# Loads and stores of one queue put into other steps of a frame: a cross-attention and mixture-of-experts kernel on one Trainium2 core

## The chip, the cores and the metric

The kernel runs on one core of a Trainium2 chip. The metric is device microseconds of one execution, lower is better. The engines are named as in the profile: PE is TensorE (PEld its weight loads), DVE is VectorE, ACT is ScalarE, POOL is GpSimd, SP is SyncE, which here does nothing but issue DMAs. SPq is SP's issuing sequencer.

## What is computed

For 128 sequences of 64 tokens of width 128: cross-attention of the tokens (queries) to a context and to themselves (64 + 64 keys) with 16 heads of 64 columns and a mask on the context keys, a residual sum, then a feed-forward part with 8 routed experts of which each token takes 2, one shared expert, and a second residual sum. All in float32.

```python
x = x + xattn(ctx_1024, layernorm(x), mask, ...)
#   k, v from concat(layer_norm(ctx), layer_norm(latents)); softmax(q k^T * scale + mask) v; @ Wo
x = x + ffn(layernorm(x), ...)
#   scores = sigmoid(xt @ gate_w); top 2, normalised -> dense [T, 8]
#   h = silu(xt @ w1) * (xt @ w3); routed = sum_e dense * (h @ w2); shared = silu(xt @ ws1) * (xt @ ws3) @ ws2
```

## The kernel before

**Groups and frames.** Four sequences (256 tokens) are a group, and there are NG = 32 groups. The program of each engine is written out as frames i = -2 to 34, and each frame as eight steps k = 0 to 7. A step treats one half of the heads of one sequence, counted e = 8 i + k over the whole program. A frame works on several groups at once: the scores of group i, the projection of group i - 1, the experts of group i - 2, the output of group i - 3. Each engine has its own order, written by hand, and they meet by semaphores alone.

**The way of the attention probabilities.** This chain runs through all engines and the DMA queue once in every step:

- PE multiplies keys and queries (L874), DVE adds the mask and takes the maximum (L672), ACT takes the exponential (L558), POOL divides by the sum (L454), DVE transposes in blocks of 32 (L687, `probsT`).
- SP's `store_probs(e - 1)` (L328) writes the 256 KB tile to DRAM, and one step later `load_probs(e - 2)` (L335) reads it back in another order with four DMAs of 64 KB into `pT`. The load waits until its store has landed.
- PE uses `pT` two steps after the load, at the head of step k, for tile e - 4 (L861). ACT and DVE then split that result in two parts (L528 and L717, `cT_hi` and `cT_lo`).

So `pT` that is loaded in step k is multiplied in step k + 2: the load of step 1 is for PE's step 3, that of step 7 for PE's step 1 of the next frame.

**The rest of SP's queue.** SP issues its DMAs one after another, in order, and waits on semaphores in between. Behind the store and the load of a step stand, in some steps, the other transfers of a frame:

- `kv_raw` (`load_kv`, L296 and L298): context and tokens of a later group, read by DVE at L758 in step 2. `mask_raw` (`load_mask`, L304): read by DVE in step 3.
- `x_res` (L359): the residual input, read by DVE at L727 in step 7. `out` (`store_out`, L379): the finished group.
- `gates_dram` (L369): the routing weights of a group, transposed in blocks of 32 (`g_denseT`, the last of twelve small DVE steps in steps 2 to 4), written to DRAM with four DMAs of 2 KB. `gates` (L351): the same weights read back, each spread over 64 partitions, with two DMAs of 256 KB. POOL multiplies them into `h` at L463 in steps 2 and 3, and PE uses that `h` at L822 in steps 6 and 7.

**PE in a step.** After L861 and L874 come a chunk of the queries (L816 to L818), parts of the projection (the same lines, `cT_hi`, `cT_lo`) and, in steps 1 to 5, one tile of the experts (the same lines, `x2T_hi`, `w_hi`), to which ACT applies a tanh (L513) and DVE a product (L701, L705).

Of the kernel before, what the change touches and what calls it, by code (L numbers as in the profile page):

```python
# [5 lines left out]
def xattn_moe_ffn_kernel(nc, x, ctx, mask, ln_m_w, ln_m_b, ln_l_w, ln_l_b, Wq, Wk, Wv, Wo,  # L6
# [7 lines left out]
    P = 128  # L14
# [4 lines left out]
    E, _, FH = w1.shape  # L19
# [4 lines left out]
    NG = B // GB  # L24
# [3 lines left out]
    NT = E * FH // P  # L28
    TT = GT // P
    QUAD = 32  # L30

    es = ExitStack()
    with es:
        def sb(name, shape, dt=fp32):
            return es.enter_context(nc.sbuf_tensor(name, shape, dt))

        def sem(name):
            return es.enter_context(nc.semaphore(name))
# [65 lines left out]
        gates = sb("gates", [P, NT, GT])  # L104
        gates_dram = nc.dram_tensor("gates_dram", [E, GT], fp32, kind="Internal").ap()
# [78 lines left out]
        gates_stored = sem("gates_stored")  # L184
        gates_loaded = sem("gates_loaded")
# [4 lines left out]
        h_routed_done = sem("h_routed_done")  # L190
# [16 lines left out]
        def after(eng, semaphore, count):  # L207

            if not isinstance(count, int) or count > 0:
                eng.wait_ge(semaphore, count)  # L210

        def frames(eng, frame, first=-2):


            for i in range(first, NG + 3):
                frame(i // 2, i % 2)

        def has(j, c, first, last):

            return not isinstance(j, int) or first <= 2 * j + c <= last  # L220
# [6 lines left out]
        def has_half(s):  # L227

            return 0 <= s < HALVES * NG
# [61 lines left out]
        @block.sync  # L291
        def _(sp):
            def load_kv(j, c):
                g, par = 2 * j + c, c % 2
                after(sp, kv_step, KV_STEPS * (g - 2) + 3)
                sp.dma_start(kv_raw[par][0:S, :, :], ctx[bass.ds(GB * g, GB), :, :].rearrange("b s d -> s b d")  # L296
                             ).then_inc(kv_loaded[par], 16)
                sp.dma_start(kv_raw[par][S:P, :, :], x[bass.ds(GB * g, GB), :, :].rearrange("b s d -> s b d")  # L298
                             ).then_inc(kv_loaded[par], 16)

            def load_mask(j, c):
                g, par = 2 * j + c, c % 2
                after(sp, mask_ready, g - 1)
                sp.dma_start(mask_raw[par][:, :, :], mask[bass.ds(GB * g, GB), :].partition_broadcast(P)  # L304
                             ).then_inc(mask_loaded[par], 16)

            for dst, src in ((wq_raw, Wq), (wk_raw, Wk)):
                sp.dma_start(dst[:, :], src).then_inc(wqk_loaded, 16)
            load_kv(0, 0)
            for dst, m, l in ((ln_w_bc, ln_m_w, ln_l_w), (ln_b_bc, ln_m_b, ln_l_b)):  # L310
                sp.dma_start(dst[0:S, :], m.partition_broadcast(S)).then_inc(ln_w_loaded, 16)
                sp.dma_start(dst[S:P, :], l.partition_broadcast(S)).then_inc(ln_w_loaded, 16)

            load_mask(0, 0)
            for n, (w, ws) in enumerate(((w1, ws1), (w3, ws3))):
                stage = w13_stage[n]
                sp.dma_start(stage[:, 0:NT * P].rearrange("p (e f) -> p e f", e=E),
                             w.rearrange("e d f -> d e f")).then_inc(ffn_w_loaded, 16)
                sp.dma_start(stage[:, NT * P:HT * P], ws).then_inc(ffn_w_loaded, 16)
            sp.dma_start(w2_sb[:, 0:NT, :], w2.rearrange("(i e) f d -> (e f) i d", e=2)).then_inc(ffn_w_loaded, 16)  # L320
            sp.dma_start(w2_sb[:, NT, :], ws2).then_inc(ffn_w_loaded, 16)
            sp.dma_start(gate_sb[:, :], gate_w).then_inc(ffn_w_loaded, 16)

            def store_probs(s):
                n = s % 3
                sp.wait_ge(probsT_ready, s + 1)
                after(sp, pT_loaded[n], 64 * (s // 3))
                sp.dma_start(probsT_dram[n], probsT[s % 2][:, :]).then_inc(probsT_stored[n], 16)  # L328

            def load_probs(s):  # L330
                n = s % 3
                sp.wait_ge(probsT_stored[n], 16 * (s // 3 + 1))
                after(sp, C_in_psum, s - 2)
                for c in range(P // QUAD):
                    sp.dma_start(pT[n][QUAD * c:QUAD * (c + 1), :].rearrange("k (a f) -> k a f", a=P // QUAD),  # L335
                                 probsT_dram[n].rearrange("(a k) (c f) -> c k a f", a=P // QUAD, c=P // QUAD)[c]
                                 ).then_inc(pT_loaded[n], 16)

            def frame(j, p):
                i = 2 * j + p  # L340
                for k in range(HALVES):
                    e = HALVES * i + k
                    if has_half(e - 1):
                        store_probs(e - 1)
                    if has_half(e - 2):
                        load_probs(e - 2)
                    if k == 0 and has(j, p, 3, NG + 1):
                        sp.wait_ge(gates_stored, 64 * (i - 2))
                        after(sp, h_routed_done, NT * (i - 3))
                        for a in range(2):  # L350
                            sp.dma_start(gates[FH * a:FH * (a + 1), :, :],  # L351
                                         gates_dram.rearrange("(r a) t -> a r t", a=2)[a, :, :].partition_broadcast(FH)
                                         ).then_inc(gates_loaded, 16)
                    if k == 1 and has(j, p, -1, NG - 3):
                        load_mask(j, p + 2)
                    if k == 2 and has(j, p, 0, NG - 1):

                        after(sp, x1_step, 3 * (i - 2) + 1)
                        sp.dma_start(x_res[p][:, :, :],  # L359
                                     x.rearrange("b s d -> (b s) d")[bass.ds(GT * i, GT), :].rearrange("(t q) d -> q t d", q=P)  # L360
                                     ).then_inc(x_res_loaded[p], 16)
                    if k == 3 and has(j, p, 4, NG + 2):
                        store_out(i - 1)
                    if k in (5, 6) and has(j, p, 2, NG):

                        sp.wait_ge(gate_step, GATE_STEPS * (i - 1))
                        after(sp, gates_loaded, 32 * (i - 2))
                        for a in (0, 1) if k == 5 else (2, 3):
                            sp.dma_start(gates_dram.rearrange("e (t a q) -> e t a q", t=TT, a=P // QUAD)[:, :, a, :],  # L369
                                         g_denseT[QUAD * a:QUAD * a + E, :, :]).then_inc(gates_stored, 16)  # L370
                    if k == 7 and has(j, p, -2, NG - 4):
                        load_kv(j, p + 3)
                if i == NG + 2:
                    store_out(i)

            def store_out(i):

                after(sp, out_ready, i - 2)
                sp.dma_start(out.rearrange("b s d -> (b s) d")[bass.ds(GT * (i - 3), GT), :].rearrange("(t q) d -> q t d", q=P),  # L379
                             out_sb[(i - 1) % 2][:, :, :]).then_inc(out_stored[(i - 1) % 2], 16)  # L380

            frames(sp, frame)
            for n in range(2):
                sp.wait_ge(out_stored[n], 16 * (NG // 2))
# [603 lines left out]
```

## Time and profile before

| | |
|---|---|
| time, median of 3 runs | 1119.97 us (1118.87 to 1121.49) |
| the profiled execution | 1118.87 us, span 1117.1 us |
| PE busy | 1076.3 us, 96% of the span |
| DVE / ACT / POOL busy | 928.3 (83%) / 789.0 (71%) / 617.0 us (55%) |
| granted clock of TensorE, mean | 0.991 |
| DMA engines | mean 158 GB/s, 176.81 MB |

The span runs from the first instruction of the program to the last; the execution's own time has 1.8 us more around it. PE is busy nearly all the time, but a share of busy time does not say which engine waits for which. In the chain of work that ended last, PE has 61% of the span, SP's issuing 14%, the DMAs 9% and DVE 8%. Matmul ends are modelled, so starts are the safer numbers on PE.

### The profile page before, as it was taken

What the parts mean: (1) busy time and instruction counts of PE and PEld (TensorE: products, weight loads), DVE (VectorE), ACT (ScalarE), POOL (GpSimd) and SP (SyncE); (2) the same over time, 40 slices, a digit from 0 to 9 for tenths busy, and PEclk for the clock granted to TensorE, in tenths of its full rate; (3) what the DMA queues carried; (4) which work ended last, traced back from release to release, by engine and by line L of the source; (5) the groups of instructions that cost most, each with busy time, mean ns of one, the idle gap of its engine ahead of it and who ended that gap; (6) DMA issues with size and microseconds to landing.
All of it is one profiled execution on the core that took longest, in us unless ns stands there. A gap on an engine that the chain in (4) does not pass through costs nothing.

```text
span 1117.1 us, 28209 instructions
## 1 busy us (share of the span) xinstructions
PE 1076.3 (96%) x7720; PEld 939.3 (84%) x7720; DVE 928.3 (83%) x4095; ACT 789.0 (71%) x2924; POOL 617.0 (55%) x717
## 2 busy tenths in 40 slices
PE   6899999999999999999999999999999999999986
PEld 5688888888888888888888888888888888888765
DVE  3878988888988888988888888888898888888856
ACT  4777777767777776777776777777777777777631
POOL 5554655565656565655555556556565556554421
PEclk9999999999999999999999999999999999999989
DMA  5454555555565545555555655555555554555541
GB/s 153 128 175 152 171 171 166 153 155 162 168 176 171 160 146 167 171 171 165 157 155 159 172 170 169 168 156 158 165 168 171 174 153 153 163 168 160 158 121 34
DMA packets 248717, 176.81 MB, mean 158 GB/s; under 512 B 29424, under 2 KB 215408, under 8 KB 248560
## 3 DMA queue, kind: packets, MB, share of 16 engines
q1 hardware_dynamic: 247376, 173.96, 52.6%
q8 instruction: 62, 1.02, 0.4%
q10 hardware_dynamic: 1184, 1.05, 0.3%
q14 instruction: 95, 0.78, 0.3%
HBM read 103.35 MB, written 71.56 MB: 157 GB/s over the span
## 4 chain that ended last, share of the span: by engine, by line
PE 61%; SPq 14%; DMA 9%; DVE 8%; issue 5%; ACT 2%; POOL 0%; DVEq 0%; POOLq 0%; ACTq 0%
PE bank L861 14%; PE bank L874 12%; PE bank L816 9%; PE bank L818 9%; PE bank L817 9%; SPq L335 8%; DMA pT<-probsT_dram 8%; PE bank L822 5%; SPq L328 2%; SPq L351 2%; DVE probsT L687 2%; DVE logits L672 1%; SPq L369 1%; ACT cT_hi L528 1%; ACT probs L558 1%
## 5 line engine op out<-in xcount | busy, mean ns | idle before, releaser
L454 POOL TENSOR_TENSOR probs<-probs,rdenom 128x512 f32<-128x512 f32 x256 | 266.7, 1042 | 339.8 <-DVE rdenom L681 335.4
L558 ACT ACTIVATE probs<-logits,neg_max 128x128 f32<-128x128 f32 x1024 | 398.8, 396 | 0.9 <-DVE neg_max L672 0.9
L874 PEld LDWEIGHTS bank<-kvT,tT 128*128 128x128 f32 x2048 | 268.9, 192 | 120.5 <-issue 102.2
L861 PE MATMUL bank<-pT,kv_f 128*128 128x512 f32 x512 | 267.5, 604 | 16.5 <-DMA pT<-probsT_dram 16.0
L874 PE MATMUL bank<-kvT,tT 128*128 128x128 f32 x2048 | 270.5, 275 | 0.0
L672 DVE CUSTOM_DVE_ANT_0 logits<-bank,mask_add 128x128 f32<-128x128 f32 x1024 | 232.5, 282 | 6.1 <-PE bank L874 5.9
L717 DVE TENSOR_TENSOR cT_lo<-bank,cT_hi 128x512 fp32r<-128x512 f32 x256 | 175.1, 684 | 60.5 <-ACT cT_hi L528 60.5
L528 ACT CAST cT_hi<-bank 128x512 fp32r<-128x512 f32 x256 | 150.1, 586 | 94.7 <-PE bank L861 94.6
L558 ACT ACTIVATION_READ_ACCUMULATOR probs<-logits,neg_max 128x1 f32 x1024 | 197.7, 193 | 0.0
L513 ACT ACTIVATE h_tanh<-bank 128x256 f32<-128x256 f32 x160 | 61.6, 385 | 179.1 <-PE bank L818 176.7
L687 DVE STREAM_TRANSPOSE probsT<-probs 128x512 f32<-128x512 f32 x256 | 175.9, 687 | 0.5 <-issue 0.5
L816 PE MATMUL bank<-latT_hi,MV_hi 128*128 128x256 f32 x512 | 166.9, 326 | 3.1 <-DVE latT_lo L746 1.5
L520 ACT COPY tT<-bank 128x512 f32<-128x512 f32 x256 | 147.3, 576 | 5.0 <-PE bank L818 4.8
L816 PE MATMUL bank<-cT_hi,MV_hi 128*128 128x256 f32 x512 | 147.3, 288 | 0.5 <-DVE cT_lo L717 0.5
L817 PE MATMUL bank<-cT_lo,MV_hi 128*128 128x256 f32 x512 | 145.4, 284 | 0.0
L818 PE MATMUL bank<-cT_hi,MV_lo 128*128 128x256 f32 x512 | 145.1, 283 | 0.0
L818 PE MATMUL bank<-latT_hi,MV_lo 128*128 128x256 f32 x512 | 144.8, 283 | 0.0
L817 PE MATMUL bank<-latT_lo,MV_hi 128*128 128x256 f32 x512 | 144.5, 282 | 0.0
L463 POOL TENSOR_TENSOR h<-h,gates 128x256 f32<-128x256 f32 x124 | 90.1, 749 | 39.9 <-DMA gates<-gates_dram 39.9
L816 PEld LDWEIGHTS bank<-latT_hi,MV_hi 128*128 128x128 f32 x512 | 97.8, 191 | 4.1 <-DVE latT_lo L746 1.7
L816 PEld LDWEIGHTS bank<-cT_hi,MV_hi 128*128 128x128 f32 x512 | 97.0, 189 | 2.3 <-DVE cT_lo L717 1.6
L817 PEld LDWEIGHTS bank<-latT_lo,MV_hi 128*128 128x128 f32 x512 | 98.5, 192 | 0.0
(102 smaller groups left out, 1986.1 us busy)
## 6 DMA issues: line engine op xcount, KB each, us to landing
probsT_dram<-probsT SPq DMA_DIRECT2D x256, 256.0 KB, 2.2
pT<-probsT_dram SPq DMA_DIRECT2D x1024, 64.0 KB, 2.2
gates<-gates_dram SPq DMA_DIRECT2D x62, 256.0 KB, 4.2
kv_raw<-in_ctx SPq DMA_DIRECT2D x32, 128.0 KB, 2.8
kv_raw<-in_x SPq DMA_DIRECT2D x32, 128.0 KB, 2.9
mask_raw<-in_mask_BxS_ik SPq DMA_DIRECT2D x32, 128.0 KB, 3.7
x_res<-in_x SPq DMA_DIRECT2D x32, 128.0 KB, 2.6
out<-out_sb SPq DMA_DIRECT2D x32, 128.0 KB, 2.1
```

The lines of the kernel that those rows point to most:

```text
L454: nc.gpsimd.tensor_tensor(by_pair, by_pair, rdenom[n][:, :].unsqueeze(2).unsqueeze(3).broadcast_to([P, PAIRS, P // QUAD, QUAD]), ALU.mult) ...
L520: nc.scalar.copy(tT[:, :, 2 * c:2 * c + 2, :].rearrange("p b h q -> p h b q"), query_bank(c, e - 1)[:, :].rearrange("p (h b q) -> p h b q" ...
L528: nc.scalar.copy(cT_hi[g % 2][:, kl % 4, kl // 4, :], C_ps[c % 2][:, :]).then_inc(cT_hi_ready, 1)
L558: nc.scalar.activation(probs[c % 4][:, :, r, :], logits[c % 2][:, r, :].rearrange("p (c k) -> p c k", k=QUAD), ACT.Exp, bias=neg_max[c % 2 ...
L672: nc.vector.tensor_tensor_reduce(out=logits[c % 2][:, r, :], in0=S_ps[c % 2][:, P * r:P * (r + 1)], in1=mask_add[g % 2][:, kl % 4, :], sca ...
L687: nc.vector.transpose(probsT[c % 2][:, :], probs[c % 4][:, :, :, :].rearrange("p c r k -> p (c r k)")).then_inc(probsT_ready, 1)
L717: nc.vector.tensor_tensor(cT_lo[g % 2][:, kl % 4, kl // 4, :], C_ps[c % 2][:, :], cT_hi[g % 2][:, kl % 4, kl // 4, :].bitcast(fp32), ALU.s ...
L816: nc.tensor.matmul(dst, w_hi, m_hi, start=first, stop=False)
L817: nc.tensor.matmul(dst, w_hi, m_lo, start=False, stop=False)
L818: return nc.tensor.matmul(dst, w_lo, m_hi, start=False, stop=last)
L861: nc.tensor.matmul(C_ps[c % 2][:, :], kv_f[g % 3][:, kl % 4, :], pT[c % 3][:, :], start=True, stop=True).then_inc(C_in_psum, 1)
L874: last = nc.tensor.matmul(S_ps[c % 2][:, P * r:P * (r + 1)], tT[:, kl % 4, hd:hd + 2, :], kvT[g % 2][:, kl % 4, :], start=True, stop=True)
```

## The change

Only the order of SP's queue changes. No transfer, no buffer and no count is added or removed, and the other engines' programs are the same. Per frame:

| transfer | step before | step after |
|---|---|---|
| `kv_raw` of a later group, 2 DMAs | 7 of the frame before | 0 |
| `mask_raw`, 1 DMA | 1 | 0 |
| `out`, 1 DMA | 3 | 0 |
| `x_res`, 1 DMA | 2 | 1 |
| `gates_dram`, 4 DMAs | two in 5, two in 6 | all in 5 |
| `gates`, 2 DMAs | 0 of the next frame | 6 |

```diff
-                    if k == 0 and has(j, p, 3, NG + 1):
-                        sp.wait_ge(gates_stored, 64 * (i - 2))
-                        after(sp, h_routed_done, NT * (i - 3))
+                    if k == 0 and has(j, p, -1, NG - 3):
+                        load_kv(j, p + 2)
+                        load_mask(j, p + 2)
+                    if k == 0 and has(j, p, 4, NG + 2):
+                        store_out(i - 1)
+                    if k == 1 and has(j, p, 0, NG - 1):
+
+                        after(sp, x1_step, 3 * (i - 2) + 1)
+                        sp.dma_start(x_res[p][:, :, :],
...
+                    if k == 5 and has(j, p, 2, NG):
+
+                        sp.wait_ge(gate_step, GATE_STEPS * (i - 1))
+                        after(sp, gates_loaded, 32 * (i - 2))
+                        for a in range(P // QUAD):
+                            sp.dma_start(gates_dram.rearrange("e (t a q) -> e t a q", t=TT, a=P // QUAD)[:, :, a, :],
+                                         g_denseT[QUAD * a:QUAD * a + E, :, :]).then_inc(gates_stored, 16)
+                    if k == 6 and has(j, p, 2, NG):
+                        sp.wait_ge(gates_stored, 64 * (i - 1))
+                        after(sp, h_routed_done, NT * (i - 2))
                         for a in range(2):
                             sp.dma_start(gates[FH * a:FH * (a + 1), :, :],
                                          gates_dram.rearrange("(r a) t -> a r t", a=2)[a, :, :].partition_broadcast(FH)
                                          ).then_inc(gates_loaded, 16)
-                    if k == 1 and has(j, p, -1, NG - 3):
-                        load_mask(j, p + 2)
-                    if k == 2 and has(j, p, 0, NG - 1):
...
-                    if k == 3 and has(j, p, 4, NG + 2):
-                        store_out(i - 1)
-                    if k in (5, 6) and has(j, p, 2, NG):
...
-                    if k == 7 and has(j, p, -2, NG - 4):
-                        load_kv(j, p + 3)
```

SP's queue from the probability load of step 5 to the end of step 7, in one frame before (`probsT_dram` is the store of a step, `pT` its four loads):

```order
L335 DMA pT0<-probsT_dram0 32x4x128 x4
L369 DMA gates_dram<-g_denseT 16x1x32 x2
L328 DMA probsT_dram2<-probsT1 128x512
L335 DMA pT1<-probsT_dram1 32x4x128 x4
L369 DMA gates_dram<-g_denseT 16x1x32 x2
L328 DMA probsT_dram0<-probsT0 128x512
L335 DMA pT2<-probsT_dram2 32x4x128 x4
L296 DMA kv_raw1<-in_ctx_1024 64x4x128
L298 DMA kv_raw1<-in_x 64x4x128
```

The same piece of the changed kernel, where L363 is the store of the gates and L369 their load:

```order
L335 DMA pT0<-probsT_dram0 32x4x128 x4
L363 DMA gates_dram<-g_denseT 16x1x32 x4
L328 DMA probsT_dram2<-probsT1 128x512
L335 DMA pT1<-probsT_dram1 32x4x128 x4
L369 DMA gates<-gates_dram 64x4x256 x2
L328 DMA probsT_dram0<-probsT0 128x512
L335 DMA pT2<-probsT_dram2 32x4x128 x4
```

Four small stores now stand ahead of step 6, the large gates loads stand between steps 6 and 7, and nothing follows the loads of step 7.

Steps 0 and 1 that follow, in the frame before the change:

```order
L328 DMA probsT_dram1<-probsT1 128x512
L335 DMA pT0<-probsT_dram0 32x4x128 x4
L351 DMA gates<-gates_dram 64x4x256 x2
L328 DMA probsT_dram2<-probsT0 128x512
L335 DMA pT1<-probsT_dram1 32x4x128 x4
L304 DMA mask_raw0<-in_mask_BxS2_ik0 128x256
```

And the same two steps of the changed kernel:

```order
L328 DMA probsT_dram1<-probsT1 128x512
L335 DMA pT0<-probsT_dram0 32x4x128 x4
L296 DMA kv_raw1<-in_ctx_1024 64x4x128
L298 DMA kv_raw1<-in_x 64x4x128
L304 DMA mask_raw1<-in_mask_BxS2_ik0 128x256
L378 DMA out_0<-out_sb1 128x2x128
L328 DMA probsT_dram2<-probsT0 128x512
L335 DMA pT1<-probsT_dram1 32x4x128 x4
L355 DMA x_res1<-in_x 128x2x128
```

The two gates loads between steps 0 and 1 have given way to four transfers of 128 KB each.

## Rows read from the trace of the kernel before

**Rows 1.** The page, busy time, share of the span, instructions: PE.

```profile
PE 1076.3 (96%) x7720; PEld 939.3 (84%) x7720; DVE 928.3 (83%) x4095; ACT 789.0 (71%) x2924; POOL 617.0 (55%) x717
```

**Rows 2.** All waits: who waited for whom, us in total, times, longest.

```profile
POOL h L463 <- DMA gates<-gates_dram: 39.9, 31, 6.7
...
PE bank L861 <- DMA pT<-probsT_dram: 16.0, 22, 2.8
```

**Rows 3.** Timeline of SP: start, us, what it issued. One frame and the one before.

```profile
517.40 1.25 SPq L351 DMA_DIRECT2D gates<-gates_dram  x2
...
521.31 0.43 SPq L304 DMA_DIRECT2D mask_raw<-in_mask_BxS_ik  x1
...
534.72 0.34 SPq L328 DMA_DIRECT2D probsT_dram<-probsT  x1
...
537.11 1.46 SPq L369 DMA_DIRECT2D gates_dram<-g_denseT  x2
538.66 0.38 SPq L328 DMA_DIRECT2D probsT_dram<-probsT  x1
...
542.55 0.38 SPq L328 DMA_DIRECT2D probsT_dram<-probsT  x1
543.03 1.82 SPq L335 DMA_DIRECT2D pT<-probsT_dram  x4
544.89 0.64 SPq L296 DMA_DIRECT2D kv_raw<-in_ctx  x1
...
547.46 0.34 SPq L328 DMA_DIRECT2D probsT_dram<-probsT  x1
547.92 2.00 SPq L335 DMA_DIRECT2D pT<-probsT_dram  x4
550.03 1.24 SPq L351 DMA_DIRECT2D gates<-gates_dram  x2
551.36 0.55 SPq L328 DMA_DIRECT2D probsT_dram<-probsT  x1
552.01 1.95 SPq L335 DMA_DIRECT2D pT<-probsT_dram  x4
```

**Rows 4.** Timeline of PE: L861 in steps 1, 1, 3, 7, 1, 3, 1.

```profile
116.04 1.13 PE L861 MATMUL bank<-pT,kv_f 128*128 128x512 f32 x2
...
515.51 1.02 PE L861 MATMUL bank<-pT,kv_f 128*128 128x512 f32 x2
...
524.29 0.70 PE L861 MATMUL bank<-pT,kv_f 128*128 128x512 f32 x1
...
542.42 0.59 PE L861 MATMUL bank<-pT,kv_f 128*128 128x512 f32 x1
...
548.52 0.59 PE L861 MATMUL bank<-pT,kv_f 128*128 128x512 f32 x1
...
557.57 0.70 PE L861 MATMUL bank<-pT,kv_f 128*128 128x512 f32 x1 [0.38 <-DMA pT<-probsT_dram]
...
1013.39 0.59 PE L861 MATMUL bank<-pT,kv_f 128*128 128x512 f32 x1
```

**Rows 5.** Line L335, issue to landing, in 539 to 541, 543 to 544.9, 551.9 to 554.

```profile
DMA to landing us min/median/max: 2.0/2.0/2.0
...
DMA to landing us min/median/max: 2.0/2.2/2.3
...
DMA to landing us min/median/max: 3.4/3.8/4.0
```

**Rows 6.** Timelines of ACT and DVE at PE's step 1, first expert tile.

```profile
520.35 0.39 ACT L513 ACTIVATE h_tanh<-bank 128x256 f32<-128x256 f32 x1 [0.50 <-PE bank L818]
...
520.77 0.42 DVE L701 SCALAR_TENSOR_TENSOR h_silu<-h_tanh,bank 128x256 f32<-128x256 f32 x1
```

**Rows 7.** Timeline of SP near the end: four gate stores, then their load.

```profile
1091.98 2.94 SPq L369 DMA_DIRECT2D gates_dram<-g_denseT  x4
1095.98 1.27 SPq L351 DMA_DIRECT2D gates<-gates_dram  x2
```

More of the change, by code:

```diff
@@ L346, in frame @@
                         load_probs(e - 2)
-                    if k == 0 and has(j, p, 3, NG + 1):
-                        sp.wait_ge(gates_stored, 64 * (i - 2))
-                        after(sp, h_routed_done, NT * (i - 3))
+                    if k == 0 and has(j, p, -1, NG - 3):
[6 more added lines that the diff above has]
+                        sp.dma_start(x_res[p][:, :, :],
+                                     x.rearrange("b s d -> (b s) d")[bass.ds(GT * i, GT), :].rearrange("(t q) d -> q t d", q=P)
+                                     ).then_inc(x_res_loaded[p], 16)
+                    if k == 5 and has(j, p, 2, NG):
[7 more added lines that the diff above has]
+                        after(sp, h_routed_done, NT * (i - 2))
                         for a in range(2):
@@ L353, in frame @@
                                          ).then_inc(gates_loaded, 16)
-                    if k == 1 and has(j, p, -1, NG - 3):
-                        load_mask(j, p + 2)
-                    if k == 2 and has(j, p, 0, NG - 1):
[L358 to L361, printed above, removed]
-                    if k == 3 and has(j, p, 4, NG + 2):
-                        store_out(i - 1)
-                    if k in (5, 6) and has(j, p, 2, NG):
[L366 to L370, printed above, removed]
-                    if k == 7 and has(j, p, -2, NG - 4):
-                        load_kv(j, p + 3)
                 if i == NG + 2:
```

## The prediction

> **What bounds the kernel now.** I read four views in this order. The page first: PE is busy 96% of the span [rows 1], so what little it waits is the only thing a reordered queue can give back, and every new wait of PE is time lost. The waits next: PE's largest wait on another unit is L861 for `pT`, 16.0 us in 22 places [rows 2]. Then the timeline of PE, which says where in a frame that is: in steady frames nearly all of it stands in step 3, as at 557.57, where PE was idle 0.38 us [rows 4]; in the frame before, PE began step 3 at 524.29 without a wait of that size. In step 1 it found its `pT` already there (515.51 and 548.52). Last the timeline of SP, to see why step 3 is late: between the loads of step 0 (547.92) and those of step 1 (552.01) stand two large gates loads [rows 3]. They cost twice. SP needs 1.24 us to issue them, and what is issued behind them lands late: the loads of step 7 land 2.2 us after issue, those of step 1 behind the gates 3.8 us after it [rows 5].
>
> The length of a frame is read from L861 of step 1, from 116.04 to 1013.39 over 27 frames [rows 4]: 897.35 / 27 = 33.24 us.
>
> **The change, part by part.** Call the store of step k S(k) and its four loads L(k).
>
> *The gates loads leave step 0.* They take their two costs with them, so the wait of PE's step 3 can go. It is worth at most the 16.0 us in all [rows 2], of which the start and the end of the kernel hold a part. POOL's wait of 39.9 us for `gates` goes too [rows 2], but POOL is busy 55% and no wait of PE of any size hangs on it, so I count nothing.
>
> *They arrive in step 6, ahead of S(7) and L(7).* This is the term that decides. Today's chain there, from rows 3 to 5: S(5) at 534.72, S(6) at 538.66, S(7) at 542.55, L(7) from 543.03, last of four issued near 544.42 and landed 2.2 us later near 546.7; PE wants them at 548.52. The slack is 1.8 us. SP stands still nowhere between S(5) and the end of L(7): each row begins 0.05 to 0.1 us after the last ended, so whatever is put in shifts the rest in full.
>
> The new chain. First, two more gate stores in step 5. Two take 1.46 us [rows 3] and four take 2.94 us [rows 7], so S(6) moves by 1.48 us from 538.66 to 540.14. S(6) and L(6) then take what S(6) and its loads took before, 0.38 + 1.82 us and two gaps of 0.1 us, and the gates load is at 542.54. That is 7.82 us after S(5). It has to wait for the gates store to land: in rows 7 the load began at 1095.98, about 1.7 us after the last of four stores was issued near 1094.25; here the last store is issued near 539.3, so it has landed by 541.1 and nothing is waited for. From the start of the gates load, the sequence gates, S, L is word for word the one that stands in steps 0 and 1 today. From the gates load to the moment at which PE begins with the last of these loads it takes 524.29 - 517.40 = 6.89 us in one frame and 557.57 - 550.03 = 7.54 us in the next [rows 3, 4]; I take the middle, 7.21 us. So L(7) is there at 542.54 + 7.21 = 549.75, and PE wants it at 548.52: it is 1.2 us late where it was 1.8 us early.
>
> *Is such a delay caught up?* S(5) of a frame comes 534.72 - 515.51 = 19.21 us after PE's step 1 of the same frame [rows 3, 4]. If it hangs on PE's step 1, there is a loop, step 1 of PE to S(5) to L(7) to the next step 1, and its length is 19.21 + 7.82 + 7.21 = 34.24 us, 1.00 us above today's 33.24. If it does not, PE catches up part of it. ACT and DVE decide for the loop [rows 6]: the first expert tile of a frame, which PE makes at the end of step 1, is waited for by ACT for 0.50 us (520.35), and DVE takes it up at 520.77, 0.03 us after ACT's tanh ends. So PE's step 1 is what ACT and DVE wait for there, and a later step 1 moves them by the same amount. The low bound, with no such link at all: S(5) then hangs on step 7 of PE in the frame before. An estimate from rows 4: PE needs 548.52 - 542.42 = 6.10 us from step 7 to step 1 and, with a frame of some 32.8 us once the waits of step 3 are gone, 26.7 us from step 1 to step 7. S(5) is 6.10 + 19.21 = 25.3 us after that step 7, and 15.03 us more bring the next `pT`: 67.0 us for two frames, 33.5 us for one, 0.3 us above today. The high bound adds that each stall of SP now counts and the slower landing always holds (7.54): 34.24 + 0.33, 1.3 us above today. I take the loop, 1.00 us, because it has almost no slack there [rows 6].
>
> *How many frames.* The gates loads stand in 31 frames (i = 2 to 32), and the last has no probabilities behind it. That leaves 30 frames: 30 x 1.00 = 30 us; bounds 30 x 0.3 = 9 us and 30 x 1.3 = 39 us.
>
> *Step 0 receives `kv_raw`, `mask_raw` and `out`.* Issue: 2 x 0.64 us for `kv_raw`, 0.43 us for `mask_raw` [rows 3], and as much for `out`, of the same 128 KB, with gaps of 0.05, some 2.3 us, against 1.24 us for the gates; L(1) is issued about 1 us later. They are 512 KB, as the gates are, but spread over a longer issue, so the landing of L(1) moves by between nothing and 1.4 us. PE's step 3, however, is now 1.0 us or more later by the wait in step 1 and wants L(1) no sooner. So this costs nothing beside the loop, and would cost up to 1 us in a frame without it. Also L(0) now waits for S(7), whose landing is slow behind the gates as that of S(1) is today; some 0.4 us, hidden in the same way. Consumers: `kv_raw` is issued a step later, near 550, and read by DVE at the end of step 2, some 5 us on; `mask_raw`, `x_res` and `out` come earlier than before. All four: 0, with 0 to 0.3 us a frame as bounds.
>
> *L(6) for PE's step 0.* Moved by 1.48 us; it landed 2.0 us after issue [rows 5], near 542.5, and PE wants it near 545. It stays ahead by about 1 us. 0.
>
> **Two rules weighed.** Rows 5 show loads behind two small gate stores landing after 2.0 us, no slower than others. The Trainium skill ("DMA: Bandwidth & Descriptors", Specifications) says that pieces under 512 B make the DMA engine read and rewrite, which would make four such stores in a row a burden of their own on L(6). By that rule the loss would be greater than forecast; the trace does not bear it out for two. The same page ("Two DMAs through the same engine are not ordered") says that transfers of one queue start in their order, by which a load has to stand behind a large one wherever that is put, and the 3.8 against 2.2 us agree.
>
> **Sum.** Against the profiled execution of 1118.87 us, 30 us more give 1148.9 us. The runs' median is 1.1 us above that execution, so 1150 us for the median, 2.7% slower.
>
> **Rivals.**
>
> - *The delay is caught up in part.* DVE's work between steps 1 and 5 hangs on its own backlog and not on PE's step 1. For it: DVE is busy 83% and runs without long idle times there. Against it: the two rows of ACT and DVE [rows 6]. It gives 9 to 18 us more: about 1133 us.
> - *The other side: the gates are hidden in step 6.* If L(7) behind the gates lands no later than PE wants it, step 3's wait disappears and nothing takes its place. The price is the 1.8 us slack at L(7): it decides as long as the shift of 1.48 us for the two stores, 1.34 us for the gates' issue and 1.6 us for the slower landing, 3.0 us less what overlaps when S(7) would have waited anyway, stays under 1.8 us. For it: nothing large is issued ahead of step 6, so the queue may be emptier than ahead of step 1. Against it: it would have to save 1.2 us out of 7.2. It gives 0.28 us a frame over 30 frames, 8 us less: 1112 us.
> - *The two collisions cancel.* L(7) is late by about what L(1) was. A frame keeps its 33.24 us: 1120 us. It needs 1.0 us less than the new chain.
> - *Both collisions bite.* Step 0 with its four transfers makes step 3 late even against a later PE, 0.3 us a frame on top: 1159 us.
>
> **Chances.** The loop as forecast, 1140 to 1156: 0.55. Both collisions or more stalls, above 1156: 0.14. Caught up in part, 1123 to 1140: 0.15. Cancelled, within 2.2 us: 0.05. Hidden, faster: 0.11. A change of less than 0.2%, about 2.2 us, can't be told from none here. So slower 0.84, same 0.05, faster 0.11. The range of 8 in 10 leaves the faster cases out and some of the top: 1128 to 1162 us.
>
> **What would show it.** In the profile of the changed kernel, L861's wait for `pT` stands in step 1 of a frame, 1 to 1.5 us in nearly every one, some 35 to 45 us in all, and has gone from step 3. S(6) begins 5.4 us after S(5). The loads of step 7 land 3.4 us or more after issue, those of step 1 in less. L861 of step 1 comes every 34.2 us. POOL waits for `gates` no more. I am wrong if the loads of step 7 land in 2.2 us with the gates ahead, if SP waits for the gates store in step 6, if S(5) stays put while PE's step 1 moves, or if step 3 still waits.

## The result and the profile after

The changed kernel takes 1155.95 us in the median of 4 runs (1153.74 to 1157.98), the kernel before 1120.73 us in the runs beside it. The ratio is 1.0305, with a 95% interval of 1.0271 to 1.0340: 35 us slower, where 30 were forecast. The profiled execution has a span of 1152.1 us against 1117.1, 35.0 us more.

The waits of the changed kernel (who waited for whom, us in total, times, longest; its L860 is L861 of before, and L369 now the gates load) answer to [rows 2]:

```profile
PE bank L860 <- DMA pT<-probsT_dram: 43.9, 42, 3.1
...
POOL h L462 <- DMA gates<-gates_dram: 2.6, 2, 2.4
```

PE's wait for `pT` has grown from 16.0 to 43.9 us. POOL's wait for the gates has gone from 39.9 to 2.6 us, and nothing came of that. The page's chain of work that ended last no longer runs mostly through PE, which had 61% of it before:

```profile
SPq 26%; PE 24%; DVE 21%; DMA 11%; issue 11%; ACT 5%; POOL 0%; DVEq 0%; POOLq 0%; ACTq 0%
```

Where in a frame PE waits is told by the timeline of PE: L860 of step 1 in the third frame, in two neighbouring frames of the middle and in frame 30. It answers to [rows 4].

```profile
117.60 0.70 PE L860 MATMUL bank<-pT,kv_f 128*128 128x512 f32 x1 [1.10 <-DMA pT<-probsT_dram]
...
531.12 0.70 PE L860 MATMUL bank<-pT,kv_f 128*128 128x512 f32 x1 [0.70 <-DMA pT<-probsT_dram]
...
565.11 0.70 PE L860 MATMUL bank<-pT,kv_f 128*128 128x512 f32 x1 [0.87 <-DMA pT<-probsT_dram]
...
1046.09 0.70 PE L860 MATMUL bank<-pT,kv_f 128*128 128x512 f32 x1 [1.40 <-DMA pT<-probsT_dram]
```

Each of these starts the moment its `pT` lands; before the change they did not wait. Over the 27 frames the step comes every (1046.09 - 117.60) / 27 = 34.39 us instead of 33.24. Those 27 frames hold 31.1 of the 35.0 us; 1.6 us had been lost by the first of these rows and 2.3 us come behind the last.

The timeline of SP for the frame between the two middle rows, which answers to [rows 3], and the landing of the loads of step 7 from line L335, which answers to [rows 5]:

```profile
550.33 0.34 SPq L328 DMA_DIRECT2D probsT_dram<-probsT  x1
550.77 1.82 SPq L335 DMA_DIRECT2D pT<-probsT_dram  x4
552.69 2.90 SPq L363 DMA_DIRECT2D gates_dram<-g_denseT  x4
555.69 0.38 SPq L328 DMA_DIRECT2D probsT_dram<-probsT  x1
556.17 1.83 SPq L335 DMA_DIRECT2D pT<-probsT_dram  x4
558.10 1.29 SPq L369 DMA_DIRECT2D gates<-gates_dram  x2
559.48 0.54 SPq L328 DMA_DIRECT2D probsT_dram<-probsT  x1
560.12 1.94 SPq L335 DMA_DIRECT2D pT<-probsT_dram  x4
...
DMA to landing us min/median/max: 3.1/3.4/3.5
```

From S(5) at 550.33 to L(7) SP never rests. Then the loads of step 7 take 3.4 us to land where they took 2.2, and PE, ready at 564.2, starts at 565.11. The loop is in these rows whole: PE's step 1 at 531.12, S(5) 19.21 us later, the gates load 7.77 us after that, PE's next step 1 7.01 us after that, 33.99 us together. In 23 of the 27 frames PE begins step 1 within 0.06 us of the landing of the last of L(7); in the other four L(7) was there 0.35 to 0.64 us before, and step 3 of the frame had waited 0.8 to 1.3 us.

### The profile page after: what moved, and what is told of

Read it like the earlier page. It is cut to its first block, busy times and chain, and to the rows that moved or that the text cites. A ratio compares the mean times of both kernels' runs of the same rounds, so it can differ in the third digit from the quotient of the medians.

```text
span 1152.1 us, 28179 instructions
## 1 busy us (share of the span) xinstructions
PE 1083.4 (94%) x7720; PEld 941.8 (82%) x7720; DVE 926.4 (80%) x4095; ACT 792.1 (69%) x2924; POOL 615.2 (53%) x717
## 3 DMA queue, kind: packets, MB, share of 16 engines
q8 instruction: 62, 1.02, 0.4%
## 4 chain that ended last, share of the span: by engine, by line
SPq 26%; PE 24%; DVE 21%; DMA 11%; issue 11%; ACT 5%; POOL 0%; DVEq 0%; POOLq 0%; ACTq 0%
SPq L335 13%; DMA pT<-probsT_dram 9%; SPq L363 6%; PE bank L860 5%; PE bank L873 4%; PE bank L815 4%; PE bank L817 3%; PE bank L816 3%; SPq L328 3%; DVE logits L671 3%; DVE probsT L686 3%; ACT probs L557 3%; SPq L369 3%; DVE h L704 2%; DVE g_eq L603 2%
## 5 line engine op out<-in xcount | busy, mean ns | idle before, releaser
L860 PE MATMUL bank<-pT,kv_f 128*128 128x512 f32 x512 | 269.3, 607 | 44.2 <-DMA pT<-probsT_dram 43.9
L860 PEld LDWEIGHTS bank<-pT,kv_f 128*128 128x128 f32 x512 | 78.3, 190 | 55.3 <-DMA pT<-probsT_dram 54.9
L816 PEld LDWEIGHTS bank<-cT_lo,MV_hi 128*128 128x128 f32 x512 | 97.5, 190 | 1.3 <-issue 1.3
```

What stands on the lines that cost most here:

```text
L816: nc.tensor.matmul(dst, w_hi, m_lo, start=False, stop=False)
L860: nc.tensor.matmul(C_ps[c % 2][:, :], kv_f[g % 3][:, kl % 4, :], pT[c % 3][:, :], start=True, stop=True).then_inc(C_in_psum, 1)
```

## The experiments

All are compared with the kernel before, run beside them on the same chip; where two experiments are set against each other, it is by their distances from the kernel before. S(k) and L(k) are the store and the four loads of step k, as in the prediction. "Frame" is the mean distance of PE's step 1 from frame 3 to frame 30 in the profiled execution, which was 33.24 us before and 34.39 after. PE's waits of one step are added up over frames 3 to 32 of its timeline.

**The gates part alone.** The kernel before with

```diff
-  if k == 0: wait for the store of the gates, load gates (2 DMAs)   # of the next frame
-  if k in (5, 6): store gates (2 + 2 DMAs)
+  if k == 5: store gates (4 DMAs)
+  if k == 6: wait for the store of the gates, load gates (2 DMAs)
   if k == 7: load_kv
```

> The kernel before with the gates part of the change alone: four gates_dram stores in step 5 and the gates loads in step 6, ahead of S(7) and L(7); kv_raw stays in step 7, mask_raw in 1, x_res in 2, out in 3. Theory (gates loads ahead of L(7) close the loop of PE step 1, S(5), L(7)): the whole loss is here, 1150 to 1157 us, L861 of step 1 every 34.0 to 34.4 us, wait for pT in step 1 and none in step 3. Rival (the step 0 bundle of kv_raw, mask_raw and out makes the loss): within 0.5% of before, 1115 to 1125 us.

Measured: 1161.32 us, ratio 1.038 (1.034 to 1.0419). The frame is 34.51 us. The waits and two of L861's rows in step 1:

```profile
PE bank L861 <- DMA pT<-probsT_dram: 48.8, 42, 4.5
...
120.62 0.70 PE L861 MATMUL bank<-pT,kv_f 128*128 128x512 f32 x1 [1.77 <-DMA pT<-probsT_dram]
...
1052.30 0.70 PE L861 MATMUL bank<-pT,kv_f 128*128 128x512 f32 x1 [1.19 <-DMA pT<-probsT_dram]
```

Step 1 holds 39.3 us of waits in 29 of 30 frames, step 3 none at all. So the whole loss is here, and 4 us above the upper end of what I expected. Why it is slower than the changed kernel stays open. With `kv_raw` still in step 7, S(0) begins behind it, 6.1 us after PE's step 7 on average instead of the 5.2 us of the changed kernel, but S(0) is not in the loop, and this was not tested by itself. Of the 8.6 us between the spans of the two profiled executions 3.2 lie in the 27 frames; 3.0 had been lost by frame 3, and the rest comes behind frame 30.

**The four stores alone.** The kernel before with

```diff
-  if k in (5, 6): for a in (0, 1) if k == 5 else (2, 3): store gates
+  if k == 5: for a in range(4): store gates
```

> The kernel before with only the four gates_dram stores put together in step 5. Theory: S(6) begins 5.4 us after S(5) instead of 3.9, L(6) still lands ahead of PE's step 0 by 0.8 us, S(7) begins where it did because step 6 has lost its two stores; no change, within 0.3% of before. Rival (the 1.5 us are part of the loss by themselves): 1.5 us a frame less what slack there is, 1135 us or more.

Measured: 1121.57 us, ratio 1.0015 (0.9997 to 1.0032), no change that can be told. The timeline of SP:

```profile
535.26 0.34 SPq L328 DMA_DIRECT2D probsT_dram<-probsT  x1
535.70 1.83 SPq L335 DMA_DIRECT2D pT<-probsT_dram  x4
537.63 2.89 SPq L369 DMA_DIRECT2D gates_dram<-g_denseT  x4
540.61 0.38 SPq L328 DMA_DIRECT2D probsT_dram<-probsT  x1
541.09 1.82 SPq L335 DMA_DIRECT2D pT<-probsT_dram  x4
543.01 0.38 SPq L328 DMA_DIRECT2D probsT_dram<-probsT  x1
```

S(6) is 5.35 us behind S(5), but S(7) is only 2.40 us behind S(6): 7.75 us in all, as it was with two and two (542.55 - 534.72 = 7.83 us [rows 3]). What the four stores do move is L(6), which PE takes in its step 0: step 0 has 4.8 us of waits in 10 frames here and 0.1 us before, while step 3 has 6.9 us where it had 9.7.

**The changed kernel with its gates loads one step later.**

```diff
-  if k == 6: wait for the store of the gates, load gates
+  if k == 7: wait for the store of the gates, load gates
```

> The changed kernel with the two gates loads one step later, in step 7 behind L(7) instead of ahead of S(7). All else as changed. Theory: L(7) lands 2.2 us after issue again and the loop is gone; what is left is the step 0 bundle, whose L(1) landed 15.6 us after PE's step 7 in the changed kernel against 14.9 before, which costs step 3 0.3 to 0.8 us a frame: 1125 to 1140 us, with the wait in step 3. If the bundle costs nothing: 1110 to 1120. Rival (any place of the gates loads costs the same since the traffic is the same): about 1150 us.

Measured: 1127.2 us, ratio 1.0078 (1.0047 to 1.0109). Moving the same two DMAs from ahead of S(7) to behind L(7) leaves 8 us over the kernel before, where there were 35: it gives back 27. The median landing of L(7) is 2.0 us after issue (frames 3 to 30), and was 3.4 in the changed kernel. The frame is 33.61 us; step 1 now has 2.3 us of waits, step 3 has 13.2 us in 18 frames and step 0 has 5.2 us in 9.

**The kernel before with both collisions taken out.**

```diff
-  if k == 0: load gates            # of the next frame
-  if k == 7: load_kv
+  if k == 3: load_kv
+  if k == 7: wait for the store of the gates, load gates
```

> The kernel before with the gates loads in step 7 behind L(7) and kv_raw in step 3; stores two and two, mask_raw, x_res and out as before. Theory: neither L(1) nor L(7) has a large transfer right ahead, PE's waits in steps 1 and 3 are both gone, the frame falls from 33.24 to 32.8 to 32.9 us: 1107 to 1114 us, up to 1% faster than before. Rival: S(0), now right behind the gates in the queue, lands late and L(1) waits for it, so step 3 stays late: 1120 us or more.

Measured: 1109.98 us, ratio 0.9917 (0.9894 to 0.9940): faster than both kernels. The frame is 32.95 us. L861 of step 1, the timeline of SP behind it, and the landing of L(1), which took 3.8 us in [rows 5]:

```profile
118.94 0.59 PE L861 MATMUL bank<-pT,kv_f 128*128 128x512 f32 x1
...
1008.61 0.59 PE L861 MATMUL bank<-pT,kv_f 128*128 128x512 f32 x1
...
544.15 1.29 SPq L370 DMA_DIRECT2D gates<-gates_dram  x2
546.57 0.35 SPq L328 DMA_DIRECT2D probsT_dram<-probsT  x1
547.35 1.76 SPq L335 DMA_DIRECT2D pT<-probsT_dram  x4
549.63 0.34 SPq L328 DMA_DIRECT2D probsT_dram<-probsT  x1
550.07 2.81 SPq L335 DMA_DIRECT2D pT<-probsT_dram  x4
...
DMA to landing us min/median/max: 2.0/2.7/3.2
```

One of the four issues of L(1) in these rows is a long one of 1.4 us (last section); over frames 3 to 30 the median landing of L(1) is 2.1 us, and was 3.6 before. The gates load uses the pause in which SP waits for DVE's transpose of step 0 (it ends at 545.44, S(0) begins at 546.57), so its issue costs nothing. PE waits 4.7 us in steps 0 to 3 over 30 frames.

**Issue without transfer.** The changed kernel, in which from the second group on each gates load brings 16 columns of 1024 instead of all. This leaves out most of the gates, so the outputs of later groups differ.

```diff
-  sp.dma_start(gates[FH * a:FH * (a + 1), :, :], ... [a, :, :] ...)
+  sp.dma_start(gates[FH * a:FH * (a + 1), 0:1, 0:16], ... [a, 0:1, 0:16] ...)   # i > 2
```

> The changed kernel with the two gates loads of step 6 still issued in place, but from the second group on with 16 of 1024 columns each (so the routing weights of later groups are stale and the output differs). The issue stays ahead of S(7), the transfer nearly goes. Theory (1.34 us of issue and 1.6 us of queueing both count, 1.8 us of slack against them): issue and the two early stores alone, 2.8 us, less what S(7) waited anyway, leave L(7) about 1 us late or less: L(7) lands 2.2 us after issue, S(7) to its landing 3.9 instead of 5.4 us, frame 33.2 to 33.4 us, 1117 to 1132 us. Rival (the place in SP's queue alone makes the loss): 1145 us or more.

Measured: 1133.14 us, ratio 1.0139 (1.0102 to 1.0176), 1 us above my range. The timeline of SP, and the landing of the loads between 540 and 556, L(5), L(6), L(7) and L(0) together:

```profile
547.14 1.15 SPq L374 DMA_DIRECT2D gates<-gates_dram  x2
548.40 0.52 SPq L328 DMA_DIRECT2D probsT_dram<-probsT  x1
549.02 1.84 SPq L335 DMA_DIRECT2D pT<-probsT_dram  x4
...
DMA to landing us min/median/max: 2.0/2.0/2.2
```

The issue is nearly as long as before (1.15 us), but the loads behind it land after 2.0 us. The kernel is 13 us over the kernel before instead of 35, so the 512 KB on their way are worth 22 of the 35 us. Of the 13 us that are left, 8 are there with the gates loads in step 7 too, so some 5 go to their place in SP's queue, hardly clear of the noise. The waits say the same: step 1 has 5.4 us in 5 frames, step 3 has 13.6 us in 15, as with the gates in step 7. The slack of 1.8 us at L(7) nearly covers the issue alone; it does not cover issue and slow landing together.

**Half a dose.** The changed kernel with one gates load in step 6 and the other in step 7.

```diff
-  if k == 6: for a in range(2): load gates half a
+  if k in (6, 7): for a in (k - 6,): load gates half a
```

> The changed kernel with one of its two gates loads in step 6, ahead of S(7), and the other in step 7, behind L(7). Theory: the loop gets shorter by one issue of 0.65 us and by about half of the queueing of 1.6 us, some 1.4 us out of 34.4, so it is at about the length of the other limits of a frame, 33.2 to 33.6 us: 1123 to 1137 us, between the changed kernel and the one with both in step 7. Rival (a load behind any 256 KB transfer is late in full): 1145 us or more.

Measured: 1136.63 us, ratio 1.0149 (1.0132 to 1.0166). With one transfer instead of two ahead of L(7) the kernel is 17 us over the kernel before, with two 35 and with none 8: two thirds of the way, and within the range. The step behind the range was not as expected, though. The last of L(7) lands 5.15 us after S(7) begins (mean of frames 3 to 30), against 5.44 with two transfers and 4.16 with none, so one transfer brings three quarters of the lateness and not half. More of the gain is the issue: S(7) is 3.39 us behind S(6) instead of 4.14.

**The bundle of step 0 by itself.** The changed kernel with its gates loads in step 7 and its gate stores two and two, as before. Against the fastest kernel above only `kv_raw`, `mask_raw` and `out` in step 0 and `x_res` in step 1 differ.

```diff
-  k == 1: load_mask    k == 2: x_res    k == 3: store_out, load_kv
+  k == 0: load_kv, load_mask, store_out    k == 1: x_res
```

> The changed kernel with the gates loads in step 7 behind L(7) and the gate stores two and two in steps 5 and 6 as before: against the kernel with gates in step 7 and kv_raw in step 3 (1110 us) only the step 0 bundle differs (kv_raw, mask_raw and out ahead of L(1), x_res in step 1). Theory: the bundle puts L(1) on PE's step 3 in most frames and costs 0.4 to 0.6 us a frame, 1122 to 1130 us; the four stores in step 5 cost nothing, so this is within 4 us of the same kernel with them in step 5 (1127 us). Rival (that kernel lost by its stores in step 5 and not by the bundle): 1108 to 1114 us.

Measured: 1127.13 us, ratio 1.0055 (1.0040 to 1.0069), 6 us over the kernel before, where the fastest kernel is 9 us below it. The bundle costs some 16 us, and the frame is 33.56 against 32.95 us; step 3 waits 16.5 us in 20 frames, and not at all in the fastest kernel. With the stores together in step 5 it was 8 us over the kernel before, no difference that can be told, so the stores are out of it here too. One frame of its SP, with L(1) at the end:

```profile
553.64 0.34 SPq L328 DMA_DIRECT2D probsT_dram<-probsT  x1
554.09 2.01 SPq L335 DMA_DIRECT2D pT<-probsT_dram  x4
556.15 0.61 SPq L296 DMA_DIRECT2D kv_raw<-in_ctx  x1
556.81 0.62 SPq L298 DMA_DIRECT2D kv_raw<-in_x  x1
557.47 0.60 SPq L304 DMA_DIRECT2D mask_raw<-in_mask_BxS_ik  x1
558.11 0.43 SPq L378 DMA_DIRECT2D out<-out_sb  x1
558.64 0.41 SPq L328 DMA_DIRECT2D probsT_dram<-probsT  x1
559.15 2.85 SPq L335 DMA_DIRECT2D pT<-probsT_dram  x4
```

L(1) begins 5.6 us after S(0) on average over frames 3 to 30, and 3.9 us after it in the fastest kernel.

**More issues ahead of the first frame.** The changed kernel with 26 extra DMAs of 4 KB, to see to what the long issues of SP belong (last section).

```diff
+  for n in range(26): sp.dma_start(spare[:, n, :], gate_w)   # before the frames
```

> The changed kernel with 26 more DMAs of 4 KB on SP's queue before the first frame, into a tile that nothing reads. In both profiles single issues of SP last 0.6 to 1.9 us longer than their median, at nearly the same places in the count of DMAs since the start (229, 313, 601, 1264). Theory: the places go by the count, so they stay near these numbers, which are 26 DMAs or half a frame earlier in the work, and the frames whose S(6) to S(7) lasts 4.7 us instead of 3.8 are other ones than 7 to 12 and 20 to 24; the time stays within 1% of the changed kernel's 1156 us. Rival (they belong to certain transfers): the same frames as before, numbers shifted by 26.

Measured: 1158.87 us, ratio 1.0343 (1.0321 to 1.0365). The time came out as expected, the theory fell and its rival held. Of the 33 long issues of the changed kernel behind its first 30 DMAs, 19 have one here within one place of their number with 26 added (numbers 710, 734 and 761 are 736, 760 and 787), and 2 within one place of the same number. S(6) to S(7) lasts over 4.2 us in frames 8 to 10 and 20 to 24, as it did there, where frame 7 had it too. Most long issues are tied to places in the work and not to the count of SP's DMAs.

## Why the prediction was right, and where its steps missed

- *What bounds the kernel, and the side.* Held. Before, PE's waits for `pT` stand in step 3 (9.7 of 12.6 us in steps 0 to 3); after, most stand in step 1 (27.9 us in 25 of 30 frames). The prediction had 35 to 45 us there and none in step 3; 5.4 us stand in step 0 and 7.3 in step 3.
- *The loop.* Held, and this was the choice that mattered. S(5) came 19.1 to 19.3 us after PE's step 1 in the mean of each kernel of the argument, whether that step waited or not (531.12 to 550.33 here, 19.21 us; over frames 5 to 29 19.27 us in the gates part alone, 19.19 us after, 19.20 us before). Within the changed kernel it lies between 19.05 and 19.25 us in each of these frames, with waits of step 1 from 0 to 2.0 us, so nothing is caught up between step 1 and step 5. The one row of ACT and the one of DVE on which the prediction rested this were thin ground for it; these distances show it. The rival with 9 to 18 us would have needed that distance to shrink.
- *The terms of the loop.* S(5) to the gates load: 7.82 us forecast, 7.77 measured, with no wait for the gate stores. From the gates load to PE: 7.21 forecast, 7.01 measured. The two together make the undisturbed frame shorter than forecast, 33.99 against 34.24 us.
- *The stalls of SP.* Missed in size: this term was kept for the high bound and belongs in the sum. The mean frame is 34.39 us, 0.4 us above the undisturbed one: the 14 frames in which the issues from S(5) to L(7) together last less than 0.5 us longer than their medians take 33.98 us, the other 13 take 34.83 us. In the changed kernel S(5) to S(7) is on the path of PE, so an issue that lasts a microsecond longer is paid in full; before, the 1.8 us of slack hid most of it. That this errs one way and the landing the other is luck, and is part of why the sum came within 5 us. A frame was forecast 1.00 us longer and became 1.15 us longer; 3.9 of the 35 us lie outside the 27 frames.
- *"The wait of PE's step 3 can go", and the bundle at nothing.* This step failed in part. Step 3 still waits, which the prediction had named as a sign of being wrong: 7.3 us in 9 frames after 9.7 us in 18. The bundle's price without the loop was put at up to 1 us a frame and was 0.61 (33.56 - 32.95); beside the loop it is hidden in most frames and not in all. In the kernel as changed it still does not add to the total: the gates part alone, without the bundle, is not faster (1161 against 1156 us).
- *L(6) for PE's step 0, put at nothing.* Missed in part. L(6) is about 1 us early in the usual frame, as forecast (0.8 us), but a long issue of SP uses that up: step 0 waits 5.4 us in 7 frames of the changed kernel, 4.8 us in 10 with the four stores alone, and 0.4 us in one frame where the stores are two and two.
- *The price of "hidden".* The prediction's list for it, 1.48 us for the stores, 1.34 for the issue and 1.6 for the landing, adds up to 4.4 us and not to the 3.0 us beside it. The stores do not belong in it: two more in step 5 are two fewer in step 6, and S(5) to S(7) stays at 7.8 us with the four stores alone. Issue and landing make 2.9 us, and the forecast itself had this right.
- *POOL and the gates.* Held: 37 us less of POOL's waiting moved nothing.
- *The rule on small pieces.* Four gate stores in a row ahead of L(6) left its landing at 2.1 us in the changed kernel, and the four stores alone left the kernel's time at a ratio of 1.0015:

```profile
DMA to landing us min/median/max: 2.0/2.1/2.2
```

The Trainium skill ("DMA: Bandwidth & Descriptors", Specifications) has pieces under 512 B read and rewritten by the DMA engine; at four times 2 KB no run here shows a price for it in the landing. The Trainium skill ("DMA: Bandwidth & Descriptors", "Two DMAs through the same engine are not ordered") also has transfers of one queue of a DMA engine start in their order; the landing after 3.4 us behind the large gates loads and 2.0 us behind the small ones agrees.

- *Hidden, or cancelled.* Both fell: they needed L(7) 1.2 and 1.0 us earlier than forecast. In the rows above PE had it 0.25 us earlier after S(5), and PE, ready at 564.2, still waited 0.87 us.

## What to carry to other kernels

A DMA queue that is issued in order has its own critical path: before a transfer is moved, write down for each load behind its new place how early it lands before its use. In this kernel a large transfer cost the load behind it twice, by its issue and by a later landing, and the loss began where the two together passed the slack. The best place found for it was where the issuing engine waits for a computation anyway. And a consumer that starts late stays late if the producer of its next input waits for it: look for that loop before counting on the delay being caught up.

## What the runs showed of the hardware

Single DMA issues of SP last 0.6 to 1.9 us longer than the median of their kind, 34 of them in the changed kernel. The timeline of SP, four loads that took 1.83 us in the step before and 3.68 us here, and the DMA queues between 384.2 and 385 us:

```profile
378.06 1.83 SPq L335 DMA_DIRECT2D pT<-probsT_dram  x4
380.30 2.92 SPq L363 DMA_DIRECT2D gates_dram<-g_denseT  x4
383.32 0.38 SPq L328 DMA_DIRECT2D probsT_dram<-probsT  x1
383.81 3.68 SPq L335 DMA_DIRECT2D pT<-probsT_dram  x4
...
q8 instruction: 1, 0.02, 13.6%
```

In that stretch the queue q8 fetched a block of instructions, one of 62 in the program (1.02 MB, by the page); a fetch lasts 1.1 us in the median. Of the 34 long issues 32 overlap such a fetch in time, where some 5 would by chance; of the 34 in the kernel with extra DMAs 32, and of the 36 in the kernel before 32. Not every fetch has one: of the 62 in the changed kernel 7 fall where SP issues nothing, and 23 overlap only issues of the usual length. That the places stay with the work when SP's DMAs are renumbered fits this, if the blocks are fetched as the program advances. It is a coincidence in time that three profiles share; that the fetch causes the long issue was not tested.
